# One transformer tower: separate attention and MLP passes per layer, or one stream of steps over all layers

## The diff under test

Each step of the tower now does the attention of group i and the MLP of group i - 5, and the steps run on across the layers: the pipeline fills once ahead of layer 0 and drains once behind layer 5. The MLP has one PSUM bank of its own, `mlp_bank`, which holds in turn each half of the hidden values, the output and the output turned back; the bank comes from `back`, which has one instead of two and is read in two halves. All layers' MLP weights are loaded at once and prepared in the first steps; at each layer's start two copies bring that layer's weights to a fixed place. One maximum now covers both heads of a pair (128x1024). The distances between the stages of the layer norms grow by one step, and the order of the small operations within a step is a new one.

```diff
-AHEAD, BEHIND = 4, 4
+AHEAD, BEHIND = 5, 6
...
+def over_steps(e, step):
+    for i in range(-AHEAD, BEHIND):
+        step(Step(0, i, i % 2, first=0))
+    with e.Fori(0, LAYERS - 1) as l:
+        with e.Fori(0, ROUNDS) as j:
+            step(Step(l, j * 2 + BEHIND, BEHIND % 2))
+            step(Step(l, j * 2 + BEHIND + 1, (BEHIND + 1) % 2))
+        for i in range(BEHIND + 2 * ROUNDS, NG + BEHIND):
+            step(Step(l, i, i % 2))
+    with e.Fori(0, ROUNDS) as j:
+        step(Step(LAYERS - 1, j * 2 + BEHIND, BEHIND % 2))
+        step(Step(LAYERS - 1, j * 2 + BEHIND + 1, (BEHIND + 1) % 2))
+    for i in range(BEHIND + 2 * ROUNDS, NG + BEHIND):
+        step(Step(LAYERS - 1, i, i % 2, end=NG))
...
-        xc1, z1, zw1 = (sb(n, [P, GC]) for n in ("xc1", "z1", "zw1"))
+        xc1 = sb("xc1", [P, 2, GC])
...
-        att = sb("att", [P, GC])
+        att = sb("att", [P, 2, GC // 2])
...
-        wcur = sb("wcur", [P, HID + HALVES * D + HALVES + 3])
+        weights = sb("mlp_weights", [P, LAYERS, LN2_AT + 2])
+        w1_all = sb("w1_all", [P, LAYERS, 2, HID], F16)
+        w1_now = sb("w1_now", [P, 2, HID], F16)
+        w2_now = sb("w2_now", [P, LN2_AT - W2_AT])
...
-        hid = sb("hid", [P, 2, HALVES, BANK])
-        y_t = sb("y_t", [P, 2, NPAIR2 * S])
+        hid = sb("hid", [P, HALVES, BANK])
+        y_t = sb("y_t", [P, NPAIR2 * S])
-        score_ps = [ps(f"score{i}", [P, BANK]) for i in range(SBANKS)]
-        turn_ps, out_ps = ps("turn", [P, BANK]), ps("attended", [P, BANK])
-        back_ps = ps("back", [P, 2, BANK])
+        pairs_ps = ps("scores", [P, SBANKS // 2, 2, BANK])
+        score_ps = [pairs_ps[:, i // 2, i % 2] for i in range(SBANKS)]
+        turn_ps, out_ps, back_ps, mlp_ps = (ps(n, [P, BANK]) for n in ("turn", "attended", "back", "mlp_bank"))
...
             @block.vector
-                    def peak(g, h):
-                            e.tensor_reduce(mx[:, h % SBANKS, :],
-                                            score_ps[h % SBANKS][:].rearrange("p (b t) -> p b t", t=S),
-                                            AX.X, ALU.max).then_inc(s.maxed, 1)
...
+                def peaks(st, k, pair):
+                    if st.live(k):
+                        e.wait_ge(s.scored, st.before(k) * H + 2 * pair + 2)
+                        e.tensor_reduce(mx[:, 2 * (pair % 2):2 * (pair % 2) + 2, :],
+                                        pairs_ps[:, pair % 2].rearrange("p h (b t) -> p h b t", t=S),
+                                        AX.X, ALU.max).then_inc(s.maxed, 1)
...
+                def divide(st, k, half):
+                    if st.live(k):
+                        e.wait_ge(s.back, st.before(k) * 2 + half + 1)
+                        back = back_ps[:].rearrange("p (n r) -> p n r", r=QROWS)
+                        e.reciprocal(rden[:], back[:, :, HD]).then_inc(s.recip, 1)
+                        e.wait_ge(s.recip, st.before(k) * 2 + half + 1)
+                        if half == 0:
+                            e.wait_ge(s.x_att, st.before(k))
+                        e.tensor_tensor(att[:, half].rearrange("p (n d) -> p n d", d=HD), back[:, :, 0:HD],
+                                        bcast(rden[:], HD), ALU.mult).then_inc(s.divided, 1)
...
+                def step(st):
+                    if st.live(-6):
+                        e.wait_ge(s.y_back, st.upto(-6))
+                        e.tensor_tensor(group(c.x, st.ring(-6)), group(c.x, st.ring(-6)),
+                                        mlp_ps[:, 0:GC].rearrange("p (b d) -> p b d", d=D),
+                                        ALU.add).then_inc(c.x_ready, 1)
+                    if st.opens_layer(-5) and st.live(-5):
+                        e.wait_ge(s.w_gained, LAYERS * 3 + 1)
+                        e.wait_ge(s.y_copied, st.before(-5))
+                        own_wait(e, c)
+                        e.tensor_copy(w2_now[:], weights[:, ds(st.layer(-5), 1), W2_AT:LN2_AT].rearrange(
+                            "p o n -> p (o n)")).then_inc(s.w_set, 1)
+                    peaks(st, 0, 1)
+                    add_bias(st, 0)
+                    divide(st, -2, 1)
+                    if st.live(5):
+                        e.wait_ge(c.x_ready, st.upto(5) - LEAD)
+                        total_of(st, 5, sum1, s.sum1, s.mean1)
+                    if st.live(4):
+                        e.wait_ge(s.sq1, st.upto(4))
+                        e.wait_ge(s.rstd1, st.before(4))
+                        e.tensor_reduce(var1[:], sq1[:], AX.X, ALU.add).then_inc(s.sqsum1, 1)
+                    peaks(st, 0, 2)
+                    add_bias(st, 1)
+                    if st.first is not None and 0 <= st.i + 1 < LAYERS:
+                        prepare_mlp(st.i + 1)
+                    peaks(st, 0, 3)
+                    add_bias(st, 2)
+                    divide(st, -1, 0)
+                    if st.live(-3):
+                        e.wait_ge(s.sq2, st.upto(-3))
+                        e.tensor_reduce(var2[:], sq2[:], AX.X, ALU.add).then_inc(s.sqsum2, 1)
+                    if st.closes_layer(-5) and st.live(-4):
+                        e.wait_ge(s.w_gained, LAYERS * 3 + 1)
+                        e.wait_ge(s.h_made, st.upto(-5) * 2)
+                        own_wait(e, c)
+                        e.tensor_copy(w1_now[:], w1_all[:, ds(st.layer(-4), 1)].rearrange(
+                            "p o a n -> p (o a) n")).then_inc(s.w_set, 1)
+                    peaks(st, 1, 0)
+                    add_bias(st, 3)
+                    if st.live(-2):
+                        e.wait_ge(s.x_att, st.upto(-2))
+                        total_of(st, -2, sum2, s.sum2, s.mean2)
...
             @block.scalar
+                def gelu(st, half):
+                    if st.live(-5):
+                        if st.opens_layer(-5) and half == 0:
+                            e.wait_ge(s.w_set, st.layer(-5) * 2 + 2)
+                        e.wait_ge(s.h_made, st.before(-5) * 2 + half + 1)
+                        e.wait_ge(s.y_made, st.before(-5))
+                        e.activation(hid[:, half, :], mlp_ps[:], ACT.Gelu, bias=B1(half),
+                                     scale=1.0 / W1_UP).then_inc(s.gelued, 1)
+                def step(st):
+                    copy_out(st, 0)
+                    if st.live(-4):
+                        e.wait_ge(s.z2, st.upto(-4))
+                        e.wait_ge(s.z2_turned, st.before(-4))
+                        e.activation(z16[:, :, 0, :], z2[:].rearrange("p (b d) -> p b d", d=D),
+                                     ACT.Copy).then_inc(s.hi2, 1)
+                    if st.live(4):
+                        e.wait_ge(s.sqsum1, st.before(4))
+                        square(st, 4, xc1[:, st.parity(4)], s.xc1, sq1, s.sq1)
+                    exps(st, 0)
+                    gelu(st, 0)
+                    if st.live(3):
+                        e.wait_ge(s.q_turned, st.upto(3))
+                        e.wait_ge(image_written[st.parity(2)], 2 * after_dma(st, 2))
+                        e.activation(qt16[:], q_turn_ps, ACT.Copy).then_inc(s.q_copied, 1)
+                    exps(st, 1)
+                    copy_out(st, 1)
+                    gelu(st, 1)
+                    square(st, -3, xc2[:], s.xc2, sq2, s.sq2)
+                    exps(st, 2)
+                    if st.live(-5):
+                        e.wait_ge(s.y_made, st.upto(-5))
+                        e.wait_ge(s.y_back, st.before(-5))
+                        e.activation(y_t[:], mlp_ps[:, 0:NPAIR2 * S], ACT.Identity,
+                                     bias=B2).then_inc(s.y_copied, 1)
+                    if st.live(-4):
+                        e.wait_ge(s.z2_turned, st.upto(-4))
+                        own_wait(e, c)
+                        e.activation(zt[:, ds(st.ring(-4) * (GB * S), GB * S)], q_turn_ps,
+                                     ACT.Copy).then_inc(s.zt_copied, 1)
+                    exps(st, 3)
+                    if st.live(1):
+                        e.wait_ge(s.weighed, st.before(0) * 4)
+                        e.wait_ge(s.q, st.upto(1))
+                        own_wait(e, c)
+                        e.activation(c.v[:, st.parity(1), :, 0:HD],
+                                     c.xt[:, ds(st.ring(1) * GC, GC)].rearrange("p (n d) -> p n d", d=HD),
+                                     ACT.Copy).then_inc(s.v, 1)
+                    if st.live(4):
+                        e.wait_ge(s.q, st.upto(4))
+                        e.wait_ge(s.q_turned, st.before(4))
+                        own_wait(e, c)
+                        e.activation(q16[:, :, :, 0, :].rearrange("p b h d -> p (b h) d"),
+                                     c.xt[:, ds(st.ring(4) * GC, GC)].rearrange("p (n d) -> p n d", d=HD),
+                                     ACT.Copy).then_inc(s.hi, 1)
+                over_steps(e, step)
...
             @block.tensor
+                def hidden(st, half):
```

(256 more changed lines are left out.)

380 lines of the change are left out of this document (51 added, 329 removed).

## What the kernel has to compute

```python
for l in range(6):                                # x: (128, 128, 64), 8 heads of 8
    xn = layernorm(x, ln1_w[l], ln1_b[l])
    qkv = xn.reshape(B, S, 8, 8).transpose(0, 2, 1, 3)
    scores = einsum('bhsd,bhtd->bhst', qkv, qkv) * scale + alibi_bias
    out = einsum('bhst,bhtd->bhsd', softmax(scores), qkv)
    x = x + out.transpose(0, 2, 1, 3).reshape(B, S, 64)
    xn = layernorm(x, ln2_w[l], ln2_b[l])
    x = x + (gelu(xn @ w1[l] + b1[l]) @ w2[l] + b2[l])     # 64 -> 256 -> 64
```

## The kernel as it stood

| | before |
|---|---|
| time, median of 3 | 4408.03 us |
| profiled execution: time / span | 4407.89 us / 4406.1 us |
| TensorE (PE) busy, whole span | 3673.7 us (83%) |
| VectorE (DVE) busy | 2575.4 us (58%) |
| ScalarE (ACT) busy | 2580.3 us (59%) |
| GpSimd (POOL) busy | 2188.3 us (50%) |
| mean granted TensorE clock | 0.95 of full speed |

### Profiler output for the unedited kernel

The page is one execution under the profiler, slowest core; times in us unless marked ns, Lnnn a source line. Parts: engine busy times, 40 slices in busy tenths (PEclk is TensorE's granted clock), DMA queues, the critical chain, the costliest instruction groups (busy, mean ns, idle before and its releaser), DMA issues. The chain is left out here.

```text
span 4406.1 us, 146505 instructions
## 1 busy us (share of the span) xinstructions
PE 3673.7 (83%) x52145; PEld 2356.7 (53%) x52145; DVE 2575.4 (58%) x5344; ACT 2580.3 (59%) x5094; POOL 2188.3 (50%) x3044
## 2 busy tenths in 40 slices
PE   5887788878888788878887887698888899589999
PEld 3554455535554455445544554377777777444443
DVE  5886388828882788368854886334545554332222
ACT  3776677767776677657765776533333333156665
POOL 3775277616771677257733775124444344423333
PEclk8999899989999899989998999899999999789999
DMA  3332133203330333023312332000000000023332
GB/s 91 96 95 58 41 96 95 77 20 98 95 96 3 97 95 95 20 80 95 95 39 61 95 95 58 0 3 3 3 2 3 3 2 3 1 68 71 76 76 57
DMA packets 246735, 248.87 MB, mean 56 GB/s; under 512 B 42384, under 2 KB 241680, under 8 KB 242192
## 3 DMA queue, kind: packets, MB, share of 16 engines
q1 hardware_dynamic: 246416, 244.29, 20.1%
HBM read 138.81 MB, written 105.38 MB: 55 GB/s over the span
## 5 line engine op out<-in xcount | busy, mean ns | idle before, releaser
L375 DVE TENSOR_REDUCE mx<-score 128x4 bf16<-128x512 f32 x1536 | 1052.4, 685 | 307.7 <-PE score L622 281.6
L519 ACT ACTIVATE prob<-score 128x512 f32<-128x512 f32 x768 | 453.9, 591 | 232.5 <-PE score L640 221.9
L470 POOL TENSOR_TENSOR rstd<-var,minus_half 128x4 f32<-128x4 f32 x384 | 395.1, 1029 | 370.8 <-DVE var L396 370.8
L657 PE MATMUL attended<-prob,v 128*32 128x128 f32 x12288 | 495.6, 279 | 95.6 <-ACT out_t L536 91.9
L385 DVE TENSOR_TENSOR biased<-score,bias 128x512 f32<-128x512 f32 x768 | 522.5, 680 | 0.7
L634 PE MATMUL score<-neg_ident,mx 128*128 128x128 bf16 x6144 | 485.4, 223 | 3.2 <-DVE mx L375 3.2
L522 ACT ACTIVATE prob<-biased 128x512 f32<-128x512 f32 x768 | 478.6, 623 | 0.0
L640 PE MATMUL score<-bias,ident 128*128 128x512 f16 x1536 | 465.6, 385 | 0.0
L1530 ACT ACTIVATE m_hid<-m_bank,m_b 128x512 f32<-128x512 f32 x512 | 324.0, 683 | 204.7 <-PE m_bank L1491 204.7
L622 PE MATMUL score<-right,left 32*128 32x128 f16 x6144 | 308.1, 219 | 128.5 <-ACT prob L519 104.7
L657 PEld LDWEIGHTS attended<-prob,v 128*32 128x32 f32 x12288 | 292.1, 109 | 229.7 <-ACT out_t L536 134.7
(11 more groups left out here) (269 smaller groups left out, 7112.4 us busy)
## 6 DMA issues: line engine op xcount, KB each, us to landing
q_image<-qt SPq DMA_DIRECT2D x768, 128.0 KB
left<-q_image SPq DMA_DIRECT2D x384, 128.0 KB, 2.1
right<-q_image SPq DMA_DIRECT2D x384, 128.0 KB, 2.2
m_gate_rows<-gates_dram SPq DMA_DIRECT2D x64, 512.0 KB, 6.2
out<-x_sb SPq DMA_DIRECT2D x8, 512.0 KB, 3.8
wcur<-mlp SPq DMA_DIRECT2D x6, 194.5 KB, 4.1
moe_w_sb<-moe_w SPq DMA_DIRECT2D x1, 1024.0 KB, 6.3
bias<-c_bias SPq DMA_DIRECT2D x2, 256.0 KB, 3.2
```

What stands on the lines that cost most here:

```text
L375: e.tensor_reduce(mx[:, h % SBANKS, :], score_ps[h % SBANKS][:].rearrange("p (b t) -> p b t", t=S), AX.X, ALU.max).then_inc(s.maxed, 1)
L470: e.tensor_tensor(rstd[:], var[:], c.minus_half[:, 0:GB], ALU.pow).then_inc(rooted, 1)
L519: e.activation(prob[:, 2 * pair + 1, :], score_ps[(2 * pair + 1) % SBANKS][:], ACT.Exp, scale=SCALE).then_inc(s.exped, 1)
L657: mm = e.matmul(out_ps[QROWS * j:QROWS * (j + 1), b * S:(b + 1) * S], c.v[:, parity, b * H + h, :], prob[:, h, b * S:(b + 1) * S], start=T ...
```

## Measured

Change in run time: +6.4%.

The kernel after takes 4689.47 us, the median of four runs (4684.09 to 4701.55), against 4407.91 us before (also the median of four). The ratio is 1.0638, with a 95% interval of 1.0611 to 1.0664: slower by about 282 us.

What follows compares the result with a forecast made beforehand. The prediction took TensorE to bound the merged step: 11.55 us plus 0.35 idle, 11.9 us. 192 steps are 2,285 us, 2,365 with filling and draining, against 2,776 before; a gain of about 410 gives 4,000 us, range 3,920 to 4,150.

Steps and rivals of the forecast that it cites:

- the term for ScalarE: In each merged step, ScalarE's attention work of 8.0 us and its MLP work of 1.76 us make 9.8 us.
- the 11.55 us forecast for TensorE: In each merged step, TensorE needs 9.26 us for attention plus 2.29 us for the MLP.
- a step of 11.9 us on TensorE: In the tower, TensorE's 11.55 us of work plus 0.35 us left idle; 192 steps take 2,285 us.
- a tower that fills once: Across the six layers, filling and draining cost about 80 us in all, against about 39 us a layer before.
- VectorE, forecast to stay at about 9.47 us: In each merged step, VectorE's busy time stays about as before, 9.47 us.
- the MLP's matmuls fill TensorE's waits: Between a shift and the next scores, MLP matmuls fill most of TensorE's 1.7 idle us a step.
- merged maxima and split divisions about cancel: On VectorE, merged maxima save roughly what split divisions and the MLP's add cost.
- five fills and six MLP passes go: In the tower, the separate MLP passes, about 72 us a layer, and five of six fills are taken away.
- The rival: The MLP's one bank chains three engines serially, stalling TensorE: a step of about 15.4 us, about 4,670 us; chance of slower 0.05.

## Review

### Why the prediction was wrong

**The main cause.** In the trace ScalarE loads a function table each time it goes from exponentials to a gelu or back. The change puts the MLP's two gelus between the attention's exponentials, so each step that has both loads a table four times: 187 of the 192 steps, 749 loads of 1.283 us, 961 us in all. With the gelu replaced by Identity, and nothing else changed, the kernel took 4006.65 us in place of 4689.47: the loads cost 683 us of its time. The Trainium skill says in "ScalarE: Activation LUTs", section "Table sets: the hidden batching unit": "Batch activation calls by set, not by function." The trace agrees: the kernel before, with its MLP in a pass of its own, needed 12 loads in the tower, against 749.

**The step that failed** is the term for ScalarE: "ScalarE 9.8" us a step, the sum of its work in the attention stretch (8.0) and in the MLP stretch (1.76) of the kernel before. Busy times of two stretches add up only if joining them adds no work. Here the joining adds 4 x 1.283 = 5.1 us of table loads a step, which the term put at nothing. From 500 to 2300 us the kernel did 149.5 steps without the loads and 114.5 with them. ScalarE without loads measured 1450.4 / 149.5 = 9.7 us a step, so the 9.8 was right for what it counted; with loads it is 1694.3 / 114.5 = 14.8 us, far over the 11.55 us forecast for TensorE. The price stood in the trace of before: six loads at the line of the gelu, one for each change of pass, 1283 ns each. They were invisible among the costliest groups because they took only 7.7 us.

**The rest of the sum held, in part by luck.** I had forecast 4,000 us from a step of 11.9 us on TensorE and a tower that fills once. Without the loads the kernel took 4006.65 us with a mean step of 11.9 us, TensorE at 93%. Inside the step two errors cancelled: TensorE was busy for 1671.64 / 149.5 = 11.2 us in place of the forecast 11.55, and idle for 0.9 us in place of 0.35. VectorE, forecast to stay at about 9.47 us, measured 1481.10 / 149.5 = 9.9 us. That the MLP's matmuls fill TensorE's waits, that merged maxima and split divisions about cancel, and that five fills and six MLP passes go, is borne out by that run as a sum; these parts were not measured one by one.

**The rival hit the number and missed the cause.** The prediction's way to slower was the serial chain through the MLP's one bank, with a step of about 15.4 us and 4,670 us. The step measured 15.5 us and the time 4689 us. But the run with Identity keeps the bank, the order and every wait, and runs at 11.9 us a step. A matching total does not show a mechanism. The one bank is not wholly free of blame: when both gelus were put next to each other, to halve the loads, TensorE waited 2.2 us a step for the first gelu before it could refill the bank, and the kernel still took 4644.88 us. That order without any load took 4175.98 us, 169 us over the order of after.

**What a load costs depends on where it stands and on the slack that is left.** With only the second of the two gelus replaced by Identity, two loads a step are left and the kernel took 4247.75 us: these two cost 241 us, 0.64 us each, and the other two a further 442 us, 1.18 us each. With the two gelus next to each other there are as many loads, 375, but they cost 4644.88 - 4175.98 = 469 us, 1.25 us each. In the kernel before, with Gelu put in the place of two copies a step and nothing else changed, 744 more loads came with 989 us more (one run), 1.33 us each, though ScalarE was busy for only 358.78 of 440 us of the attention there. Not all of that is waiting for loads: of the 5.3 us by which an attention step grew, 3.4 us are TensorE's idle time and 1.9 us its matmuls, slower at a granted clock of 0.83 in place of 1.00. The scores go through two pairs of banks in turn, so TensorE cannot run far ahead: a load that delays an exponential delays the scores that want its bank. The waits of the kernel after, from 500 to 2300 us, show it:

```profile
PE scores L663 <- ACT prob L562: 190.4, 207, 1.2
...
PE mlp_bank L776 <- ACT hid L588: 159.5, 114, 1.4
```

These are the scores that wait for an exponential, and the MLP's second matmuls that wait for the gelu behind its load. Together they are 349.9 / 114.5 = 3.1 us a step. With Identity in place of the gelu the first of them is gone from the same stretch, and the second is 2.4 us over the whole tower. So they are most of the 3.7 us by which the loads lengthen a step in that stretch, from 12.0 to 15.7 us. The other 0.6 us is TensorE's own busy time, 1350.36 / 114.5 = 11.8 us against 11.2, at a granted clock of 0.97 in place of 1.00.

### What to carry to other kernels

Before two passes are merged, list the functions that each asks of ScalarE, and count how often the merged order changes between sets: that count times the load's duration, read from the profile even where it is a tiny row, belongs in the per-step sum. Busy times of separate stretches add up only when the order within the merged step brings no such change of state. When a result matches a rival's number, still take the supposed cause away alone; here that told the two apart in one run.

### What the runs showed of the hardware

A change of table took 1.31 us from the end of one activation to the start of the next: the exponential ended at 1101.24 us and the gelu began at 1102.55 us, with the load of 1.28 us between. Neighbours without a load overlap: the exponential that began at 1105.53 us ended at 1106.15, and the copy behind it began at 1106.05. So a change delayed the next activation by about 1.4 us. The Trainium skill gives, in "ScalarE: Activation LUTs", section "What ACT_TABLE_LOAD costs", about 1283 ns for the load, which the trace shows, and a further drain of about 1380 ns, 2.66 us for each change. By that page four changes would take 10.6 us a step, an estimate; the measured step of 15.7 us, of which 9.7 us is ScalarE's other work, has no room for it, and the measurement decides.

The mean granted clock from 500 to 2300 us was 1.00, the level of 2.4 GHz, with the gelu as Identity (TensorE busy 93%); 0.97 after (75%); 0.95 in the kernel before (81%); and 0.84, a mix of both levels (1.2 and 2.4 GHz), in the kernel before with Gelu in its copies (70%). It did not follow the busy share alone: the kernel before has a higher share than after and a lower clock. Its clock was 1.00 in the attention from 560 to 840 us, then 0.57 from 965 to 985 us, in the gap behind the MLP pass where TensorE was busy for 1.51 of 20 us, and 0.66 in the next 20 us. How much of the 989 us of the run with Gelu in the copies is due to the clock was not separated further than the 1.9 us a step above.
